# A three-part token model on one core: RoPE attention, expert network and PSUM banks laid out anew, all queues reordered

## The chip, the cores and the metric

One core of one Trainium2 chip runs the whole program. The metric is the device time of one execution in microseconds; lower is better. The engines are TensorE (PE, its weight loads shown as PEld), VectorE (DVE), ScalarE (ACT), GpSimd (POOL) and SyncE (SP), which issues the DMAs.

## The reference

64 sequences of 128 tokens, 64 features each. Everything is fp32.

```python
h = tok_mlp(coords)                          # 3 -> 16 -> 32 -> 64, layer norms and ReLU
# first attention, two groups of 32 features, per query q and key k:
Q, K, V = (ln(h) @ W.T for W in (Wq, Wk, Wv))
a = relu(sum_d relu(Q[q,d] - K[k,d]) * w_mlp[d] + b);  a = softmax_k(a)
h = h + a @ V
# RoPE attention: 4 heads of 16, 2 key/value heads, causal, T = 128
x = ln(h);  n = rmsnorm(x) * ln1
q, k, v = n @ wq.T, n @ wk.T, n @ wv.T
q, k = q*cos + rotate_half(q)*sin, k*cos + rotate_half(k)*sin
x = x + softmax(q @ k.T / 4, causal) @ v @ wo.T
# mixture of experts: 8 experts of width 170, the best two of each token weigh in
f = rmsnorm(x) * ln2;  p = softmax(f @ router.T);  wt = top2(p) / (sum + 1e-9)
out = sum_e wt[e] * (silu(f @ w1[e].T) * (f @ w3[e].T)) @ w2[e].T
h = h + (x + out)
```

## The kernel before, in words

**Stages.** A prologue (lines 408 to 448, 644 to 700, 968 to 1003) computes the token network and stores it in DRAM. Then 32 pairs of sequences pass the first attention, and 16 groups of four sequences (pairs `a` and `b`) pass RoPE attention and the experts.

**First attention, a pair.** `front_stat`, `front_norm`, `front_mm` and `front_split` normalise, transpose, project to queries and keys and split them into two halves of 16 bits (`pk`). The sum over features of relu(q-k) is taken in 8 rounds of 16 queries (`ROUNDS`, line 50, one letter a round): in a `v` round DVE writes max(q, k) for 16 queries into `ring` with one instruction (`mx`, line 1049), in a `g` round POOL does so with 16 TENSOR_SCALARs in four quarters (`pm`, line 836), in an `a` round ACT writes relu(q-k) with 16 activations (`rl`, line 733). PE adds each round up with the signs of the weights, on four groups of 32 output columns (`rnd`, lines 509 and 516); `rnd.0` takes off the keys. A round's place in `ring` serves the next pair once PE has read it. Then come `soft_m`, `soft_e`, `soft_pt`, `soft_pv` and `pair_add`.

**RoPE attention, a group.** `f_stat`, `f_norm`, `f_tr`, `f_v`; `f_q` and `f_k` project queries, turned queries, keys and turned keys, one PSUM bank each, 128 rows with half of the weights zero (line 470). DVE multiplies them by cosine and sine (lines 1008, 1009) and adds (`qe`, line 1098; `ke`, block diagonal over heads, half by DVE in line 1106, half by POOL in line 869). `f_sc` makes the scores of one sequence in its own bank `pF[n]` (line 560) and adds the mask, `f_max` the maxima and their scaled negatives (lines 1110, 1113), `f_exp` the exponentials, `f_turn` the transposes, `f_val` the values with the row sum as column 17 (line 572, the turned weights stationary), `f_weigh` divides (lines 1117, 1119), `f_yt` transposes and `f_wo` projects.

**Experts, a group.** `f_rms`, `f_x2`, `f_xs`: the normed rows in two fp16 halves, one above the other on the partitions (`xs`, `xsT`). `f_route` and `f_top` choose experts. The 8 x 170 hidden units are 11 tiles. A step `f_h.n` is four fp16 products into two banks (lines 607 to 612), Silu on ACT (line 792), a product on DVE (line 1151); even and odd steps have their own two banks. `f_e.n` is the second product of sequence n, 11 fp32 products (line 620), `f_o` weighs, `f_s` sums over the experts on POOL (lines 877 to 885), `store` writes.

**Order.** Each engine's queue is the list `ORDER[engine]`, written out. `sequence` (line 328) repeats it for each j: an item `rnd.4:b+1` is part 4 of a round for pair `b` of group j+1, `f_h.2-1` belongs to group j-1. So the items of one turn of the loop belong to different groups. Waits are semaphore counts within the parts; the helper `before` makes a part wait until the group before has freed a buffer.

```python
ROUNDS = "vvvvvgaa"
NR = len(ROUNDS) + 1
ISSUE = [0, 1, 2, 6, 3, 4, 5, 7]       # order in which PE takes the rounds
```

PSUM has 8 banks: `pT` two (one for each pair of a group), `pA` for the front, `pQ` for the prologue, `pF` four.

Of the kernel before, what the change touches and what calls it, by code (L numbers as in the profile page):

```python
# [1326 lines left out]
```

## Time and profile before

| what | us |
|---|---|
| median of three runs (lowest, highest) | 1165.87 (1164.37, 1168.31) |
| the profiled execution | 1170.24 |
| its span in the profile | 1168.5 |
| PE / DVE / ACT / POOL busy | 969.9 / 923.8 / 716.0 / 758.9 |

The profile is one execution; its time lies 1.7 us around the span. "x" is a count, `out<-in` names the tiles, a time after it is busy time or the mean of one instruction, and the bracket or the last column is idle time of the engine and what ended it. fp32 products stand as two records each. PE's records overlap: what a product costs in a row of them is the distance of the starts.

### The profile page before, as it was taken

The numbers are of one execution on the slowest core, as the hardware profiler recorded it, in microseconds if no ns is written. First come the engines' busy times: TensorE is split into PE (matmuls) and PEld (weight loads), VectorE is DVE, ScalarE is ACT, GpSimd is POOL, SyncE is SP. The second block draws the span as 40 slices with busy tenths as digits, with TensorE's granted clock in tenths as the row PEclk, the third lists the DMA queues.
The fourth block names the chain that finished last, engine by engine and source line by source line (L and its number), as shares of the span: only waits on it lengthen the run. The fifth ranks groups of instructions, "written<-read, shape, count | busy, mean of one in ns | idle before, by whom it ended". The sixth has DMA issues, their size and how long they took to land.

```text
span 1168.5 us, 21469 instructions
## 1 busy us (share of the span) xinstructions
PE 969.9 (83%) x6714; PEld 613.2 (52%) x6714; DVE 923.8 (79%) x1917; ACT 716.0 (61%) x2117; POOL 758.9 (65%) x932
## 2 busy tenths in 40 slices
PE   4456988888898888889898888998888988898867
PEld 3313636565655636465554636565554636565634
DVE  5878787878879787978879797888879787876644
ACT  3356775848385775848476775748486774846332
POOL 5488847668584957667484857668494847756221
PEclk9756789898979999897989999798989989897969
DMA  3200000000000000000000000000000000000000
GB/s 124 64 25 6 3 8 4 10 3 11 2 11 2 2 11 2 9 2 11 2 7 7 2 11 2 9 2 11 2 5 8 2 9 1 10 1 10 5 1 6
DMA packets 22714, 12.43 MB, mean 11 GB/s; under 512 B 9704, under 2 KB 22272, under 8 KB 22424
## 3 DMA queue, kind: packets, MB, share of 16 engines
q1 hardware_dynamic: 22680, 12.01, 3.6%
q8 instruction: 17, 0.28, 0.1%
q14 instruction: 17, 0.14, 0.0%
HBM read 7.81 MB, written 4.19 MB: 10 GB/s over the span
## 4 chain that ended last, share of the span: by engine, by line
PE 43%; DVE 24%; ACT 18%; issue 11%; POOL 3%; DMA 0%; DVEq 0%; ACTq 0%; SPq 0%; POOLq 0%
DVE ring L1049 8%; PE pT L509 6%; PE pF L620 5%; PE pF L470 5%; PE pT L516 5%; PE pF L572 5%; ACT ring L733 5%; DVE hh L1151 4%; PE pF L560 3%; ACT fp L762 3%; ACT sg L792 3%; PE pT L529 2%; PE pF L584 2%; POOL ring L836 2%; ACT L792 2%
## 5 line engine op out<-in xcount | busy, mean ns | idle before, releaser
L836 POOL TENSOR_SCALAR ring<-pk 128x128 f32<-128x128 f32 x512 | 411.9, 820 | 9.6 <-PE pT L509 4.0
L1049 DVE TENSOR_TENSOR ring<-pk 128x2048 f32<-128x2048 f32 x160 | 369.5, 2321 | 7.8 <-ACT pk L723 6.7
L733 ACT ACTIVATE ring<-qk 128x128 f32<-128x128 f32 x1024 | 320.1, 408 | 55.6 <-PE pT L516 55.6
L620 PE MATMUL pF<-W,hh 128*128 128x128 f32 x1408 | 168.9, 278 | 22.9 <-DVE oe L1156 12.3
L620 PEld LDWEIGHTS pF<-W,hh 128*128 128x128 f32 x1408 | 160.5, 192 | 32.2 <-DVE oe L1156 18.7
L792 ACT ACTIVATE sg<-pF 128x512 f32<-128x512 f32 x176 | 103.4, 596 | 61.2 <-PE pF L612 58.7
L509 PE MATMUL pT<-ring,sg 128*32 128x512 f16 x1536 | 126.7, 454 | 10.0 <-DVE ring L1049 5.9
L1151 DVE TENSOR_TENSOR hh<-sg,pF 128x512 f32<-128x512 f32 x176 | 117.0, 683 | 19.2 <-ACT sg L792 18.9
L877 POOL TENSOR_TENSOR o<-oe 128x512 f32<-128x512 f32 x32 | 68.2, 2132 | 88.3 <-DVE oe L1156 88.3
L753 ACT ACTIVATE fxT<-pF 128x256 f32<-128x256 f32 x16 | 6.1, 384 | 181.2 <-PE pF L536 181.2
L572 PE MATMUL pF<-vf,r 128*128 128x17 f32 x512 | 85.2, 307 | 12.2 <-ACT r L767 12.1
L572 PEld LDWEIGHTS pF<-vf,r 128*128 128x128 f32 x512 | 80.4, 243 | 23.9 <-ACT r L767 23.9
L560 PE MATMUL pF<-ke,qe 128*128 128x512 f32 x128 | 69.1, 622 | 28.1 <-issue 20.5
L607 PE MATMUL pF<-xsT,w1h 128*128 128x512 f16 x176 | 69.9, 397 | 26.7 <-ACT sg L792 26.7
L762 ACT ACTIVATE fp<-pF,fnm 128x128 f32<-128x128 f32 x256 | 72.3, 396 | 26.5 <-DVE fnm L1113 25.0
L509 PEld LDWEIGHTS pT<-ring,sg 128*32 128x32 f16 x1536 | 41.0, 106 | 87.5 <-issue 50.7
L611 PE MATMUL pF<-xsT,w3h 128*128 128x512 f16 x176 | 69.9, 397 | 17.1 <-DVE hh L1151 12.2
L847 POOL TENSOR_TENSOR frr<-fu,half 128x4 f32<-128x4 f32 x16 | 18.3, 1141 | 94.2 <-DVE fu L1085 94.2
L516 PE MATMUL pT<-ring,sg 128*32 128x512 f32 x512 | 77.6, 682 | 0.0
L608 PE MATMUL pF<-xsT,w1l 128*128 128x512 f16 x176 | 69.6, 396 | 0.0
L1110 DVE TENSOR_REDUCE fmx<-pF 128x4 f32<-128x512 f32 x64 | 44.3, 691 | 32.0 <-PE pF L562 31.8
L612 PE MATMUL pF<-xsT,w3l 128*128 128x512 f16 x176 | 68.2, 388 | 0.0
(187 smaller groups left out, 1724.5 us busy)
## 6 DMA issues: line engine op xcount, KB each, us to landing
h_scratch<-ring SPq DMA_DIRECT2D x8, 256.0 KB, 2.5
hin<-h_scratch SPq DMA_DIRECT2D x32, 64.0 KB, 1.8
h<-h_scratch SPq DMA_DIRECT2D x32, 64.0 KB, 1.8
out<-fo SPq DMA_DIRECT2D x16, 128.0 KB, 1.9
W<-wts SPq DMA_DIRECT2D x1, 1508.0 KB, 8.5
hh<-w SPq DMA_DIRECT2D x1, 1408.0 KB, 11.4
K<-kf SPq DMA_DIRECT2D x1, 276.0 KB, 2.8
W<-wts SPq DMA_DIRECT2D x1, 124.0 KB, 2.7
```

The lines of the kernel that those rows point to most:

```text
L509: last = nc.tensor.matmul(bank(s)[32 * j:32 * j + 32, :], sg16[:, 32 * r:32 * r + 32], halves(ring[:, 4 * r + j, :])[:, :, part_of], start ...
L516: last = nc.tensor.matmul(bank(s)[32 * j:32 * j + 32, :], sg32[:, 32 * r:32 * r + 32], ring[:, 4 * r + j, :], start=False, stop=n == NR - ...
L560: nc.tensor.matmul(pF[n][:], qe[:, n, :], ke[:, n, :, :].rearrange("p h t -> p (h t)"), start=True, stop=False)
L572: last = nc.tensor.matmul(pF[n][:, KW * h:KW * h + KW], fpT[n][:, h, :], vf[:, n, h * NKV // NH, :], start=True, stop=True)
L607: nc.tensor.matmul(one[:], w1h[:, n, :], xsT[:], start=True, stop=False)
L620: last = nc.tensor.matmul(pF[n % 2][:, C * e0:C * e0 + 2 * C], hh[:, t, 128 * n:128 * n + 128], w("w2")[:, P * t:P * t + P], start=t == 0, ...
L733: ins = nc.scalar.activation(ring[:, 4 * r + j, T * i:T * i + T], qk[s][:, T:2 * T], ACT.Relu, bias=qk[s][:, q:q + 1], scale=-1.0)
L762: last = nc.scalar.activation(fp[n][:, h, :], pF[n][:, T * h:T * h + T], ACT.Exp, bias=fnm[n][:, h:h + 1], scale=HD ** -0.5)
L792: nc.scalar.activation(sg[n % 2][:], pF[2 * (n % 2)][:], ACT.Silu).then_inc(S["f_sg"], 1)
L836: ins = nc.gpsimd.tensor_scalar(ring[:, 4 * r + j, T * i:T * i + T], pk[s][:, T:2 * T], ABOVE, pk[s][:, q:q + 1], ALU.min, ALU.max)
L1049: nc.vector.tensor_tensor(ring[:, 4 * r:4 * r + 4, :].rearrange("p j (i t) -> p j i t", i=4), pk[s][:, 0:T].rearrange("p (i j v) -> p v j ...
L1151: nc.vector.tensor_tensor(hh[:, n, :], sg[n % 2][:], pF[2 * (n % 2) + 1][:], ALU.mult).then_inc(S["f_hh"], 1)
```

## The change

What it does, by parts:

- **Rounds.** `ROUNDS` has four `v` rounds and two `g` rounds. The keys of a pair are copied into a PSUM bank (`pK`, `front_key`), and `mx` reads them there; the queries stay in SBUF.
- **RoPE.** A head's 32 partitions hold the 16 query features and, beside them, the 16 turned ones; the table `cs` has cosine in the one half and sine in the other. One projection for queries and one for keys (`f_qk`), each sequence half on its own 64 rows of the array; one product each on DVE (`f_qe`, `f_rk`). For the keys `f_kk` multiplies by a matrix that adds the two halves and repeats the sum; ACT writes the four diagonal blocks of `ke`. The factor 1/4 is in the query's table.
- **Heads in two banks.** The scores, turned weights and values of the four sequences alternate between the halves of `pY`. `f_val` has the values stationary, on four groups of 32 output columns, and a second set of products with ones that gives the row sums for each output; `f_weigh` takes the reciprocal of 128 columns and gives `yT` already transposed. `f_yt` falls away; `f_wo` is four products.
- **Experts.** No fp16 halves: `x2` is transposed by fp32 products into both halves of the partitions; `w1` lies in the upper and `w3` in the lower 64 rows of `wh`. A step is two fp32 products of 64 rows each. Three banks `pH` go round, so that a step waits for the Silu of the one before. The routing chain is 18 operations instead of 22, spread over the turn.
- **Prologue.** No splitting of the weights on POOL; twelve small loads more and one in two parts.
- **Order.** All five lists are new; the second half of the attention of group j-1 and the last expert steps and second products of group j-2 are in one turn.

```diff
-ROUNDS = "vvvvvgaa"
+ROUNDS = "vvvvggaa"
-ISSUE = [0, 1, 2, 6, 3, 4, 5, 7]
+ISSUE = [0, 1, 4, 6, 2, 3, 5, 7]
 ORDER["sync"]
+        "res:a+1 hin:a+3 hin:b+3 store-2 res:b+1 ",
 ORDER["tensor"]
+        "f_sc.2-1 front_norm:a+1 f_h.9-2 rnd.7:b rnd.8:b f_h.10-2 front_mm:a+1 f_sc.3-1 f_e.0-2 soft_pt:b "
+        "f_turn.2-1 soft_pv:b f_e.1-2 f_e.2-2 f_turn.3-1 f_e.3-2 front_norm:b+1 f_val.2-1 f_val.3-1 rnd.0:a+1 "
+        "front_mm:b+1 f_tr f_wo-1 f_v rnd.1:a+1 rnd.2:a+1 rnd.3:a+1 rnd.4:a+1 f_qk f_xs-1 rnd.5:a+1 f_h.0-1 "
+        "f_route-1 f_kk rnd.6:a+1 f_h.1-1 rnd.7:a+1 rnd.8:a+1 f_h.2-1 rnd.0:b+1 f_h.3-1 f_sc.0 f_h.4-1 f_sc.1 "
+        "rnd.1:b+1 rnd.2:b+1 rnd.3:b+1 f_h.5-1 rnd.4:b+1 f_turn.0 f_turn.1 soft_pt:a+1 rnd.5:b+1 f_h.6-1 "
+        "f_val.0 rnd.6:b+1 f_val.1 f_h.7-1 soft_pv:a+1 f_h.8-1 ",
 ORDER["scalar"]
+        "soft_pt:b rl.0:a+1 f_turn.2-1 f_exp.3-1 rl.1:a+1 f_turn.3-1 rl.2:a+1 rl.3:a+1 front_norm:b+1 "
+        "rl.4:a+1 rl.5:a+1 f_tr front_mm:b+1 rl.6:a+1 f_rms-1 front_split:b+1 f_v rl.7:a+1 rl.0:b+1 f_xs-1 "
+        "rl.1:b+1 f_h.0-1 f_ke f_h.1-1 rl.2:b+1 f_h.2-1 rl.3:b+1 f_h.3-1 soft_m:a+1 rl.4:b+1 f_h.4-1 f_exp.0 "
+        "f_exp.1 soft_e:a+1 f_h.5-1 f_turn.0 f_turn.1 f_h.6-1 soft_pt:a+1 rl.5:b+1 f_h.7-1 rl.6:b+1 f_h.8-1 "
+        "rl.7:b+1 f_h.9-1 front_norm:a+2 soft_m:b+1 f_h.10-1 f_route-1 front_mm:a+2 soft_e:b+1 "
+        "front_split:a+2 f_exp.2 ",
 ORDER["gpsimd"]
+        "front_stat:b+1 pm.0:a+1 pm.1:a+1 pm.2:a+1 pm.3:a+1 f_stat f_s.0-2 f_s.1-2 pm.4:a+1 f_rms-1 pm.5:a+1 "
+        "pm.6:a+1 pm.7:a+1 pm.0:b+1 pm.1:b+1 pm.2:b+1 pm.3:b+1 pm.4:b+1 front_stat:a+2 f_norm pm.5:b+1 "
+        "pm.6:b+1 pm.7:b+1 ",
...
                 elif part == "f_qk":
+                    for m in range(2):
+                        for b in range(2):
+                            rows = slice(C * b, C * b + C)
+                            last = nc.tensor.matmul(half_y(b)[:, 256 * m:256 * m + 256], ropew[rows, 2 * m, b, :],
+                                                    fxT[rows, :, :], start=True, stop=True)
+                elif part == "f_kk":
+                    nc.tensor.matmul(half_y(0), twin[:], rk[:].rearrange("p n t -> p (n t)"),
+                                     start=True, stop=True).then_inc(S["f_kk"], 1)
...
                 elif part == "f_val":
+                    for at in range(2):
+                        for h in range(NH):
+                            values = ones32[:, 0:HP] if at else vf[:, n, h * NKV // NH, :]
+                            last = nc.tensor.matmul(heads(n)[HP * h:HP * h + HP, T * at:T * at + T], values,
+                                                    fpT[n % 2][:, h, :], start=True, stop=True, skip_group_check=True)
...
                 elif part == "f_h":
+                    else:
+                        nth(pe, "f_sg", g, NT, n)
...
+                    nc.tensor.matmul(one(n)[:], wh[0:C, P * n:P * n + P], xsT[0:C, :], start=True, stop=True)
+                    nc.tensor.matmul(three(n)[:], wh[C:P, P * n:P * n + P], xsT[C:P, :],
+                                     start=True, stop=True).then_inc(S["f_h13"], 1)
...
+                elif part == "f_ke":
+                    act.wait_ge(S["f_kk"], g + 1)
+                    for h in range(NH):
+                        rows = slice(HP * h, HP * h + HP)
+                        last = nc.scalar.activation(ke[rows, :, h, :], half_y(0)[rows, :].rearrange(
+                            "p (n t) -> p n t", n=4), ACT.Copy)
...
+                elif part == "front_key":
+                    nc.vector.tensor_copy(keys(s), pk[s][:, T:2 * T]).then_inc(S["a_key"], 1)
...
-                        pk[s][:, T:2 * T].unsqueeze(1).unsqueeze(1).to_broadcast([P, 4, 4, T]),
+                        keys(s).unsqueeze(1).unsqueeze(1).to_broadcast([P, 4, 4, T]),
                         ALU.max).then_inc(S["i_mx"], 1)
...
                 elif part == "f_weigh":
+                    nc.vector.reciprocal(frd[n % 2][:], heads(n)[:, T:2 * T]).then_inc(S["f_rd"], 1)
+                    nc.vector.tensor_tensor(yT[:, n, :], heads(n)[:, 0:T], frd[n % 2][:],
                                             ALU.mult).then_inc(S["f_y"], 1)
```

## Rows read from the trace of the kernel before

**Rows 1.** The page, parts 1 and 4: busy time by engine, and the chain's shares.
```profile
PE 969.9 (83%) x6714; PEld 613.2 (52%) x6714; DVE 923.8 (79%) x1917; ACT 716.0 (61%) x2117; POOL 758.9 (65%) x932
...
PE 43%; DVE 24%; ACT 18%; issue 11%; POOL 3%; DMA 0%; DVEq 0%; ACTq 0%; SPq 0%; POOLq 0%
```

**Rows 2.** Stages: span, busy us (x count) by engine, granted clock, DMA.
```profile
core 0: us, PE busy (x) PEld busy (x) DVE busy (x) ACT busy (x) POOL busy (x), PEclk, DMA share, GB/s
500.81:568.37 67.56, 60.40 (x420) 38.00 (x414) 55.18 (x116) 43.74 (x132) 45.03 (x57) 0.87 0.02 6
533.60:547.70 14.10, 13.62 (x88) 8.92 (x91) 10.85 (x24) 10.07 (x38) 10.34 (x12) 0.52 0.07 19
```

**Rows 3.** Timeline of PE in that turn: start us, us, what, count.
```profile
502.00 5.18 PE L620 MATMUL pF<-W,hh 128*128 128x128 f32 x44 [0.46 <-DVE hh L1151]
...
514.74 3.67 PE L470 MATMUL pF<-fxT,W 128*128 128x256 f32 x16
...
519.23 1.53 PE L509 MATMUL pT<-ring,sg 128*32 128x512 f16 x24
...
550.86 0.39 PE L607 MATMUL pF<-xsT,w1h 128*128 128x512 f16 x1
551.08 0.38 PE L608 MATMUL pF<-xsT,w1l 128*128 128x512 f16 x1
```

**Rows 4.** Timeline of PE, stretch 518.30:518.37, columns as in rows 3.
```profile
518.04 0.38 PE L470 MATMUL pF<-fxT,W 128*128 128x256 f32 x1
518.35 0.64 PE L516 MATMUL pT<-ring,sg 128*32 128x512 f32 x4
```

**Rows 5.** POOL's lines, its L836 (ns min/median/max), and a piece of its timeline.
```profile
L836 POOL TENSOR_SCALAR ring<-pk 128x128 f32<-128x128 f32 x512 | 411.9, 820 | 9.6 <-PE pT L509 4.0 <-ACT pk L723 3.2 <-DMA h_scratch<-ring 2.1
...
L869 POOL TENSOR_TENSOR ke<-r 32x512 f32<-32x512 f32 x32 | 46.5, 1453 | 16.3 <-DVE r L1009 15.4
...
L836 POOL TENSOR_SCALAR ring<-pk x512: 363/372/4564, 61.9 to 1067.7; 128x128 f32<-128x128 f32 x171
...
561.36 1.42 POOL L836 TENSOR_SCALAR ring<-pk 128x128 f32<-128x128 f32 x4
```

**Rows 6.** DVE: groups by line and shape (busy us, mean ns, idle before).
```profile
L1049 DVE TENSOR_TENSOR ring<-pk 128x2048 f32<-128x2048 f32 x160 | 369.5, 2321 | 7.8 <-ACT pk L723 6.7 <-DMA h_scratch<-ring 0.8
...
L1151 DVE TENSOR_TENSOR hh<-sg,pF 128x512 f32<-128x512 f32 x176 | 117.0, 683 | 19.2 <-ACT sg L792 18.9
...
L1098 DVE TENSOR_TENSOR qe<-r 128x512 f32<-128x512 f32 x16 | 10.9, 681 | 0.0
...
L1117 DVE RECIPROCAL frd<-pF 128x4 f32<-128x4 f32 x64 | 11.1, 173 | 6.8 <-PE pF L572 6.7
...
L982 DVE RECIPROCAL prs<-psd 128x8 f32<-128x8 f32 x8 | 1.5, 189 | 0.0
...
L982 DVE RECIPROCAL prs<-psd 128x32 f32<-128x32 f32 x2 | 0.7, 348 | 1.1 <-ACT psd L655 1.1
```

**Rows 7.** ACT: groups by line and shape, columns as in rows 6.
```profile
L792 ACT ACTIVATE sg<-pF 128x512 f32<-128x512 f32 x176 | 103.4, 596 | 61.2 <-PE pF L612 58.7 <-DVE hh L1151 2.2
...
L767 ACT ACTIVATE r<-pF 128x512 f32<-128x512 f32 x64 | 41.1, 675 | 1.7 <-PE pF L567 1.2
...
L792 ACT ACT_TABLE_LOAD x16 | 20.5, 1283 | 0.3
```

**Rows 8.** Timeline of the prologue, POOL and SyncE's queue.
```profile
37.25 1.27 POOL L817 TENSOR_TENSOR ring<-ring,W 128x512 f32<-128x512 f32 x1 [6.58 <-DVE ring L988]
...
40.22 0.95 SPq L366 DMA_DIRECT2D h_scratch<-ring  x2
```

**Rows 9.** The end: L516 by line, timeline of the last expert steps.
```profile
L516 PE MATMUL pT<-ring,sg x512: 590/592/1063, 71.9 to 1077.1; 128*32 128x512 f32 x171
...
1138.05 0.59 PE L607 MATMUL pF<-xsT,w1h 128*128 128x512 f16 x1
...
1151.02 0.69 DVE L1151 TENSOR_TENSOR hh<-sg,pF 128x512 f32<-128x512 f32 x1 [0.22 <-ACT sg L792]
```

More of the change, by code:

```diff
@@ L323, in bank, with front, half_y, heads @@
             return pT[:, 512 * s:512 * s + 512]
+        def front(p, s):
+            return half_y(p) if isinstance(p, int) and p < 2 else bank(s)
+        def half_y(n):
+            return pY[:, 512 * n:512 * n + 512]
+        def heads(n):
+            return half_y((n + 1) % 2)
+        def keys(s):
+            return pK[:, T * s:T * s + T]
+        def one(n):
+            return pH[(1 + 2 * n) % 3]
+        def three(n):
+            return pH[(2 + 2 * n) % 3]
+        def mixed(n):
+            return pH[(2 * NT + 1 + n) % 3]
         def halves(x):
@@ L534, in do @@
                     pe.wait_ge(S["f_x"], g + 1)
+                    before(pe, "f_y", g, 4)
                     for i in range(2):
-                        last = nc.tensor.transpose(pF[2][:, 128 * i:128 * i + 128],
+                        last = nc.tensor.transpose(half_y(0)[:, 128 * i:128 * i + 128],
                                                    fxr[:, 2 * i:2 * i + 2, :].rearrange("p b c -> p (b c)"),
@@ L587, in do @@
                 elif part == "f_xs":
-                    pe.wait_ge(S["f_xs"], g + 1)
+                    pe.wait_ge(S["f_xf"], g + 1)
+                    if not (isinstance(g, int) and g == 0):
+                        pe.wait_ge(S["f_oe"], g * 4 - 2)
                     for b in range(4):
-                        last = nc.tensor.transpose(pF[1][:].bitcast(F16)[:, 128 * b:128 * b + 128],
-                                                   xs[:, b, :, :].rearrange("p a c -> p (a c)"), hc("ident"))
+                        for rows in (slice(0, C), slice(C, P)):
+                            last = nc.tensor.matmul(pH[0][rows, 128 * b:128 * b + 128], x2[:, b, :], k("ident"),
+                                                    start=True, stop=True, skip_group_check=True)
                     last.then_inc(S["f_xst"], 1)
@@ L595, in do @@
                     for b in range(4):
-                        dst = pF[2][:, NE * b:NE * b + NE]
-                        nc.tensor.matmul(dst, xsT[:, 128 * b:128 * b + 128], wrh[:], start=True, stop=False)
-                        last = nc.tensor.matmul(dst, xsT[:, 128 * b:128 * b + 128], wrl[:], start=False, stop=True)
+                        last = nc.tensor.matmul(pH[0][:, NE * b:NE * b + NE], xsT[0:C, 128 * b:128 * b + 128],
+                                                w("router")[0:C, :], start=True, stop=True)
                     last.then_inc(S["f_lg"], 1)
                 elif part == "f_h":
-                    one, three = pF[2 * (n % 2)], pF[2 * (n % 2) + 1]
+                    if n == 0:
+                        pe.wait_ge(S["f_xsT"], g + 1)
+                        before(pe, "f_oe", g, 4)
+                    else:
+                        nth(pe, "f_sg", g, NT, n)
                     if n == 1:
@@ L711, in do @@
                     act.wait_ge(S["a_tr"], p + 1)
-                    nc.scalar.activation(xT[:], pA[:, 384:512], ACT.Copy).then_inc(S["a_xT"], 1)
+                    nc.scalar.activation(xT[:], front(p, s)[:, 384:512], ACT.Copy).then_inc(S["a_xT"], 1)
                 elif part == "front_mm":
@@ L761, in do @@
                     for h in range(NH):
-                        last = nc.scalar.activation(fp[n][:, h, :], pF[n][:, T * h:T * h + T], ACT.Exp,
-                                                    bias=fnm[n][:, h:h + 1], scale=HD ** -0.5)
+                        last = nc.scalar.activation(fp[n % 2][:, h, :], heads(n)[:, T * h:T * h + T], ACT.Exp,
+                                                    bias=fnm[n][:, h:h + 1])
                     last.then_inc(S["f_p"], 1)
@@ L789, in do @@
                         nth(act, "f_hh", g, NT, n - 1)
-                    elif n == 0:
-                        act.wait_ge(S["f_ms"], g + 1)
-                    nc.scalar.activation(sg[n % 2][:], pF[2 * (n % 2)][:], ACT.Silu).then_inc(S["f_sg"], 1)
+                    nc.scalar.activation(sg[n % 2][:], one(n)[:], ACT.Silu).then_inc(S["f_sg"], 1)
             for p in range(2):
```

365 lines of the change are left out of this document (164 added, 201 removed), and 25 rows, old and new, of the table ORDER.

## The prediction

> **What bounds the kernel now.** I read the page's busy shares and chain first: TensorE (PE) is busy 83% and VectorE (DVE) 79% of the span, and the chain that ended last changes hands all the time: PE 43%, DVE 24%, ScalarE (ACT) 18%, issue 11% [rows 1]. No engine alone is the bound; queues in fixed order hand work to each other. So I went on to one steady turn of the loop, which makes one group of four sequences. It takes 67.56 us, and in it PE is busy 60.4, DVE 55.2, ACT 43.7 and GpSimd (POOL) 45.0 us [rows 2]. Sixteen such turns are 1081 of the 1168.5 us.
>
> PE's 60.4 us hide two things. The granted clock is 0.87 in the mean of the turn, and 0.52 in one stretch of 14.1 us, which is the lower level of 1.2 GHz [rows 2]: if PE held all up, (1 - 0.87) x 67.56 = 8.8 us a turn. And a record is longer than its pitch: by the starts, at full clock, an fp16 128x512 product is 0.215 us, so the four of an expert step 0.87; three fp16 rounds 1.36 (1.53 less 0.17 of the last record); the second expert product of a sequence pair 44 records in 5.2, 0.118 each, as loads of 128 columns set it; the projections 16 records in 3.6 [rows 3]. Eight fp32 records on four column groups take from 518.35 to 519.23 us, 0.88 [rows 3, 4]; one fp32 product of 512 columns has two of them in series, 0.87. One turn is then: scores 4 x (0.87 + 0.22) = 4.3, transposes 3.3, values of both attentions 5.6, front 1.6, rounds 2 x (7 x 0.45 + 2 x 0.88) = 9.9, expert products 9.5 and 10.4, projections 3.6, the rest 1.6: 49.8 us. Clock and waits make up the others.
>
> POOL's row is the most telling. Its TENSOR_SCALAR takes 372 ns in the median, 363 at least, but 820 in the mean and 4564 at most, two of DVE's 2.3 us maxima; beside a DVE product with one operand in PSUM four take 1.42 us [rows 5, 6]. So the maxima, both operands in SBUF, hold POOL up, by 32 x 0.45 = 14 us a turn.
>
> **The change, part by part, a turn each.**
>
> *DVE.* One VectorE round less per pair: 2 x 2.32 = 4.6 off. Rotation: four products, `qe` and two of `ke`, by 0.68 each, 4.8, become two products, 1.4: 3.4 off. `fnm` falls away, 4 x 0.17; the two `xs` operations, 0.7 by half of 0.68 each; some four small ones of the routing, 0.8. That is 10.2 [rows 6]. Added: the two key copies into PSUM have no row; they lie between the 0.17 of 4 columns and the 0.68 of 512. I take 0.3 each, nearer in width to the first. The maximum with keys in PSUM has no row either: 128x512 takes 683 ns with a PSUM operand and 681 without, so I leave it at 2.32; four such short ones, 2.73, are the upper bound, 8 x 0.41 = 3.3 more. The reciprocal grows from 4 to 128 columns. The rows at 8 and 32 columns, 189 and 348 ns, give 6.6 ns a column, so 0.99 us; 4 x (0.99 - 0.17) = 3.3, and 0.3 for the wider product behind it [rows 6]. Sum: 55.2 - 10.2 + 4.2 = 49.2 us.
>
> The Trainium skill's VectorE: DVE Perf Modes, section First, the fixed hardware budget, has the reciprocal divide with a repeat count of 8. At 8 cycles a column it would be about 1.1 us, half a microsecond a turn over the slope of the rows.
>
> *POOL.* Twice the TENSOR_SCALARs, 64. Freed of the maxima they take 0.37 each, 23.8, where 32 took 26.2 in the mean. `ke` goes, 2.9: about 41 us with shorter pauses [rows 5]. Not freed, 64 x 0.82 = 52, and POOL comes to 69 us.
>
> *ACT.* Four `ke` copies come in, up to 0.68 each, 2.7; `yT` goes, 0.4. Silu's table is loaded once a turn, and so is Exp's again, 1.28 each. In the new order exponentials stand between `f_h.4` and `f_h.5`, so four loads, 2.6 more [rows 7]. Sum 43.7 + 4.9 = 48.6 us.
>
> *PE.* The projections fall from 16 records to 8, 1.0 if halves overlap (-2.6), and `f_kk` adds 0.87. An expert step becomes two fp32 products, each with 64 rows of the array. If the row halves run together, it stays at 0.87. The nearest row is on columns: four fp32 products on four column groups start within the same 0.01 us [rows 4]. So I take the halves as parallel; 2 x 0.87 is the upper bound. The values' loads of 128 columns, 0.9 a sequence, become 32 columns on four groups, 0.5 (-1.6). `f_xs` and `f_route` become fp32, 0.9 each, +1.3; `wo` +0.4, `yt` -0.2. Sum 48.0. A change of tile shape costs 0.08 us in the one place where I can read it: the last projection starts 0.31 before the round behind it, its pitch is 0.23 [rows 3, 4]. Some 22 more changes, half of them under waits: 0.9.
>
> *Waits and order.* The engines now carry 41 to 49 us, where DVE had 55; the turn comes out of the queues. I laid PE's new queue end to end with these pitches and looked each wait up in the other queues. It waits for exp.2, behind the pair's `soft_e`, 0.9; before `f_tr` for all four `f_y`, that is two 1 us reciprocals behind `f_val.3`, 2.3; in `f_qk` and `f_xs` for `vf` and the norm over POOL, 1.1; in `f_h.0` for `xsT`, 0.7; in `f_h.2`, `.3` and `.6` for Silu behind `f_ke`, ring rounds and a table load, 2.2; in `soft_pt`, 0.6. Together 7.8: 48.0 + 0.9 + 7.8 = 56.7 us at full clock. The new chain through three banks is serial, 0.87 + 0.2 + 0.60 + 0.05 = 1.72 us a step; rounds and scores put between the steps cover it. `mx` now waits for the key copy too, with nothing urgent behind it. In POOL's queue `f_s` waits for `f_o.3` with `pm.4` behind it, which `rnd.7` needs: by my order about 2 us in hand. On SyncE `res:b` now stands behind a store that waits for that same `f_s`; a load lands in 2 us and is wanted half a turn later.
>
> *Clock.* The low stretch follows on the scores and turns with their waits, which the new order breaks up, and PE is asked for 48 of 61 us rather than 49.8 of 67.6. I take half of the loss, 4.3; bounds 0 and 8.8. **The turn: 61.0 us**, bounds 56 and 65.
>
> *Ends.* Up to 62 us nothing is gained or lost: 13 more loads lengthen SyncE's queue by some 6 us, under a wait to 40.2; POOL is rid of the weight splitting and yet waits for DVE, as before it waited 6.6 us [rows 8]. Were that cover gone, it would cost the 6. The rounds end at 1077, 1015 us for 16 turns, 66 less than 16 x 67.56, because the first turns are light; in proportion that shrinks by 6. Behind them are 91 us. There nothing covers the steps: 11 take 13.0 us now, 1.18 each, 1.72 after, 6 more, and a deeper pipeline, 3 [rows 9].
>
> **Sum.** 16 x (67.56 - 61.0) = 105, less 6 and 9: 90 us off the profiled execution's 1170.24 us, 1080. The median of the runs, 1165.87, is 4.4 below that execution, so **1076 us**.
>
> **The rivals.**
> *Row halves don't run together* (slower). Place: `f_h` and `f_qk`. Price 11 x 0.87 + 1.0 = 10.6 us of PE, of which waits take in some 1.5: turn 70, tail 9 longer, 1229 us. It decides from the point where a step takes 1.4 us instead of 0.87, since then 16 turns eat the 90. For it: no row shows row halves. Against: column groups are fully parallel. 0.08.
> *Keys in PSUM don't free POOL.* Turn 70 us, 1220 us. Against: 1.42 us for four beside a product that reads PSUM. 0.04.
> *Low clock through the attention.* If the short bursts keep PE at 1.2 GHz for 27 us a turn, 13.5 us, the turn is 70, 1220 us; at 20 us of it no gain is measured. That 14 us run low now is for it, the denser queue against. 0.08.
> *Each change of tile shape drains the array.* A drain is bounded by what a record has beyond its pitch, 0.38 - 0.215 = 0.17 us [rows 3]; 22 x 0.17 = 3.7 instead of 0.9: turn 64, 1124 us, and up to 1150 where `pm.4` comes late as well. 0.16. The Trainium skill's TensorEngine Tiling, Key Properties, states that changing the tiling mode drains the engine. The trace's 0.08 us is less than a full drain by this bound.
> *Better than laid out*: full clock, turn under 58, below 1028 us. 0.07.
>
> **How the numbers follow.** The forecast (turn 58 to 63) has 0.57. Range 1020 to 1150, turns of 57.5 to 65.5: little is left out below, the slower cases above. Under 0.3% a measurement of this kernel can't be told from no change. Faster: 0.57 + 0.16 + 0.07 = 0.80. Same 0.03 and slower 0.17 share the other three.
>
> **What would show it.** Right: TENSOR_SCALAR on POOL under 0.45 us in the mean; the two products of an expert step within 0.9 us; reciprocals of 1 us; four table loads a turn; a turn of 58 to 64 us. Wrong: steps of 1.7 us on PE; POOL's mean above 0.7; a granted clock near 0.5 for over a third of a turn; Silu ending most of PE's idle time.

## The result, and the profile after

Median of four runs: **1028.5 us** (1024.2 to 1033.6) against 1165.1 for the kernel before (four runs); ratio 0.8825, 95% interval 0.8776 to 0.8874. The forecast was faster, 1076 us, range 1020 to 1150: the sign held, the time lies in the range, and the gain was 137 us where 90 were summed up. The range held in part by luck: the turn came out below the forecast's own bounds, and a longer tail took a part of that back (see below). The profiled execution took 1031.1 us with a span of 1029.3.

The page of the changed kernel, parts 1 and 4, beside [rows 1]:

```profile
PE 904.0 (88%) x7354; PEld 518.6 (50%) x7354; DVE 811.9 (79%) x1681; ACT 785.2 (76%) x2196; POOL 594.7 (58%) x1411
...
PE 33%; ACT 29%; POOL 15%; issue 12%; DVE 8%; SPq 1%; DMA 1%; POOLq 0%; ACTq 0%; DVEq 0%
```

One turn and the stretches behind the last rounds of the changed kernel (span, then busy time and count of PE, PEld, DVE, ACT and POOL, granted clock, DMA share, GB/s), beside [rows 2]:

```profile
515.55:570.54 54.99, 52.21 (x457) 30.18 (x455) 48.05 (x101) 47.81 (x136) 36.21 (x89) 1.00 0.03 7
896.70:960.00 63.30, 52.41 (x321) 31.38 (x318) 28.78 (x81) 28.54 (x64) 11.33 (x16) 0.84 0.01 3
960.00:980.00 20.00, 13.70 (x133) 12.07 (x132) 6.18 (x11) 5.17 (x16) 7.02 (x10) 0.84 0.04 8
980.00:1000.00 20.00, 15.23 (x36) 5.17 (x35) 5.44 (x12) 4.18 (x7) 0.00 (x0) 0.50 0.00 0
1000.00:1029.30 29.30, 19.38 (x104) 13.11 (x100) 7.71 (x22) 3.90 (x6) 5.81 (x8) 0.67 0.03 5
```

In this turn PE is full but for 2.8 us, with a granted clock of 1.00, that is 2.4 GHz all the time (two of the 13 turns measured below take 56.3 us at 0.97). Behind the rounds the clock is low. The groups by line and shape (busy us, mean ns, idle before), beside [rows 5 to 7]:

```profile
L868 POOL TENSOR_SCALAR ring<-pk 128x128 f32<-128x128 f32 x1024 | 362.6, 381 | 19.9 <-ACT pk L754 15.9 <-DMA h_scratch<-ring 2.1 <-PE pT L534 1.9
...
L1072 DVE TENSOR_TENSOR ring<-pk,pK 128x2048 f32<-128x2048 f32 x128 | 291.1, 2278 | 0.8 <-DMA h_scratch<-ring 0.4
...
L1128 DVE RECIPROCAL frd<-pY 128x128 f32<-128x128 f32 x64 | 60.7, 949 | 15.4 <-PE pY L604 15.4
...
L824 ACT ACT_TABLE_LOAD x31 | 39.8, 1283 | 0.5
...
L794 ACT ACTIVATE ke<-pY 32x512 f32<-32x512 f32 x64 | 37.7, 589 | 2.8 <-PE pY L583 2.2
...
L818 ACT ACT_TABLE_LOAD x16 | 20.5, 1283 | 0.3
...
L800 ACT ACT_TABLE_LOAD x15 | 19.2, 1283 | 0.3
...
L1064 DVE COPY pK<-pk 128x128 f32<-128x128 f32 x32 | 9.2, 288 | 1.8 <-ACT pk L754 1.3
```

PE's timeline of the same turn (start us, us, what, count, idle before), beside [rows 3]: an expert step with its two row halves, and the values.

```profile
525.74 0.43 PE L604 MATMUL pY<-fpT,vf 128*32 128x128 f32 x8
525.99 0.40 PE L604 MATMUL pY<-fpT,ones 128*32 128x128 f32 x8
...
529.46 0.44 PE L561 MATMUL pY<-K,fxr 128*128 128x128 f32 x2 [1.32 <-DVE yT L1130]
...
533.58 1.13 PE L577 MATMUL pY<-fxT,W 64*128 64x256 f32 x8
535.00 1.09 PE L619 MATMUL pH<-K,x 128*64 128x128 f32 x16 [0.29 <-DVE x L1143]
...
536.78 0.69 PE L639 MATMUL pH<-xsT,wh 64*128 64x512 f32 x1
536.79 0.69 PE L640 MATMUL pH<-xsT,wh 64*128 64x512 f32 x1
537.32 0.59 PE L639 MATMUL pH<-xsT,wh 64*128 64x512 f32 x1
537.33 0.59 PE L640 MATMUL pH<-xsT,wh 64*128 64x512 f32 x1
537.75 0.95 PE L625 MATMUL pH<-W,xsT 64*128 64x8 f32 x8
538.63 1.13 PE L583 MATMUL pY<-rk,twin 128*128 128x512 f32 x2
```

**Where the time came from.** The first pair's products start at about 63 us in both kernels. The last round ends at 1077 us before and 897 after: 180 us less. Behind it lie 91.4 us before and 132.6 after: 41 more. 180 - 41 = 139, the difference of the two spans.

The distance from one start of `f_kk` to the next gives the turn of the changed kernel: 55.23 us in the mean of 13 turns (207.44 to 925.37 us). For the kernel before, three turns in a row show what one window could not:

```profile
524.85:592.41 67.56, 60.40 (x415) 38.01 (x415) 55.17 (x115) 43.74 (x131) 45.02 (x58) 0.87 0.02 6
592.41:658.14 65.73, 57.07 (x414) 36.67 (x415) 54.91 (x115) 43.30 (x131) 45.56 (x58) 0.92 0.02 6
658.14:722.82 64.68, 55.72 (x415) 34.98 (x415) 54.78 (x115) 43.32 (x131) 45.43 (x58) 0.95 0.02 6
```

They repeat with a period of three, mean 65.99 us. The window of [rows 2] was the longest, with the lowest clock. So a turn gained 10.8 us, not 12.3.

### The profile page after: what moved, and what is told of

Its sections match the earlier page's. It is cut to its first block, busy times and chain, and to the rows that moved or that the text cites. A ratio compares the mean times of both kernels' runs of the same rounds, so it can differ in the third digit from the quotient of the medians.

```text
span 1029.3 us, 23048 instructions
## 1 busy us (share of the span) xinstructions
PE 904.0 (88%) x7354; PEld 518.6 (50%) x7354; DVE 811.9 (79%) x1681; ACT 785.2 (76%) x2196; POOL 594.7 (58%) x1411
## 4 chain that ended last, share of the span: by engine, by line
PE 33%; ACT 29%; POOL 15%; issue 12%; DVE 8%; SPq 1%; DMA 1%; POOLq 0%; ACTq 0%; DVEq 0%
PE pH L639 14%; POOL ring L868 6%; ACT ring L764 5%; ACT sg L824 5%; ACT att L776 3%; ACT ke L794 3%; ACT fp L800 3%; PE pH L649 3%; ACT L824 3%; PE pT L534 3%; POOL o L898 2%; PE pT L541 2%; ACT L800 2%; PE pH L619 2%; PE pY L590 2%
## 5 line engine op out<-in xcount | busy, mean ns | idle before, releaser
L868 POOL TENSOR_SCALAR ring<-pk 128x128 f32<-128x128 f32 x1024 | 362.6, 381 | 19.9 <-ACT pk L754 15.9
L1072 DVE TENSOR_TENSOR ring<-pk,pK 128x2048 f32<-128x2048 f32 x128 | 291.1, 2278 | 0.8 <-DMA h_scratch<-ring 0.4
L639 PE MATMUL pH<-xsT,wh 64*128 64x512 f32 x352 | 211.7, 683 | 24.1 <-ACT sg L824 17.6
L640 PE MATMUL pH<-xsT,wh 64*128 64x512 f32 x352 | 211.8, 683 | 0.0
L649 PE MATMUL pH<-W,hh 128*128 128x128 f32 x1408 | 167.9, 278 | 1.7 <-DVE hh L1156 1.4
L649 PEld LDWEIGHTS pH<-W,hh 128*128 128x128 f32 x1408 | 163.6, 194 | 9.3 <-DVE hh L1156 9.0
L1156 DVE TENSOR_TENSOR hh<-sg,pH 128x512 f32<-128x512 f32 x176 | 119.9, 681 | 59.9 <-ACT sg L824 59.4
L824 ACT ACTIVATE sg<-pH 128x512 f32<-128x512 f32 x176 | 105.1, 597 | 68.3 <-PE pH L640 65.7
L639 PEld LDWEIGHTS pH<-xsT,wh 64*128 64x128 f32 x352 | 54.8, 195 | 122.4 <-ACT sg L824 95.3
L1128 DVE RECIPROCAL frd<-pY 128x128 f32<-128x128 f32 x64 | 60.7, 949 | 15.4 <-PE pY L604 15.4
L800 ACT ACTIVATE fp<-pY,fnm 128x128 f32<-128x128 f32 x256 | 71.4, 383 | 0.2
L590 PE MATMUL pY<-ke,qe 128*128 128x512 f32 x128 | 71.4, 640 | 0.1
L640 PEld LDWEIGHTS pH<-xsT,wh 64*128 64x128 f32 x352 | 54.8, 195 | 0.0
```

Source lines behind the costliest of these rows:

```text
L590: nc.tensor.matmul(heads(n), qe[:, n, :], ke[:, n, :, :].rearrange("p h t -> p (h t)"), start=True, stop=False)
L639: nc.tensor.matmul(one(n)[:], wh[0:C, P * n:P * n + P], xsT[0:C, :], start=True, stop=True)
L640: nc.tensor.matmul(three(n)[:], wh[C:P, P * n:P * n + P], xsT[C:P, :], start=True, stop=True).then_inc(S["f_h13"], 1)
L649: last = nc.tensor.matmul(mixed(n)[:, C * e0:C * e0 + 2 * C], hh[:, t, 128 * n:128 * n + 128], w("w2")[:, P * t:P * t + P], start=t == 0, ...
L800: last = nc.scalar.activation(fp[n % 2][:, h, :], heads(n)[:, T * h:T * h + T], ACT.Exp, bias=fnm[n][:, h:h + 1])
L824: nc.scalar.activation(sg[n % 2][:], one(n)[:], ACT.Silu).then_inc(S["f_sg"], 1)
```

## The experiments

A turn is always the distance of the same instruction, `f_kk` or `f_sc.0`, in the mean of some twelve turns of one profile, if not said otherwise. A ratio is to the kernel before, measured beside the run; from one series to the next that kernel's median lay between 1164.7 and 1168.5 us, so two changed kernels of different series that lie less than some 4 us apart can't be told apart. Runs 7 and 8 edit the kernel before, run 11 builds on 9 and run 12 on 11, all others edit the changed kernel. "Theory A" and "theory B" are those of the expectation that stands in front of each result.

**1. Keys from SBUF again.**

```diff
-                        keys(s).unsqueeze(1).unsqueeze(1).to_broadcast([P, 4, 4, T]),
+                        pk[s][:, T:2 * T].unsqueeze(1).unsqueeze(1).to_broadcast([P, 4, 4, T]),
```

> The changed kernel with one edit: the maxima of VectorE read the keys from SBUF again (the copy into PSUM stays). Theory A, keys in PSUM are what frees POOL: TENSOR_SCALAR on POOL goes from 381 ns in the mean back towards the 820 of the kernel before, 64 a turn take 52 us instead of 24, POOL's turn is 36 + 28 = 64 us and POOL bounds it: turn 65 to 70 us, 1180 to 1260 us. Theory B, POOL was slow for another reason (its place beside PE's reads of the ring): mean stays under 0.45 us, 1029 us within 1%.

The copy of the keys into PSUM stays in. 1122.5 us, ratio to before 0.9619 (0.9579 to 0.9658). POOL's group, columns as above:

```profile
L868 POOL TENSOR_SCALAR ring<-pk 128x128 f32<-128x128 f32 x1024 | 559.6, 563 | 18.4 <-ACT pk L754 16.3 <-DMA h_scratch<-ring 2.1
```

Theory A in kind: the same instructions go from 381 to 563 ns in the mean, and the longest takes 4578 ns instead of 613. Its size was too high, 563 and not 820. The 820 ns were of the kernel before, where ten maxima a turn stand beside 32 of POOL's instructions; here eight stand beside 64. Counted by the maximum, the loss is nearly the same: (559.6 - 362.6) / 128 = 1.5 us here, (411.9 - 196.1) / 160 = 1.3 us in the kernel before by run 7.

POOL gets to 51 to 54 us of turns of 58.2 and 61.3 us in alternation (mean 59.7, +4.5). So it is not the bound. PE now waits 3.5 us a turn for `yT`, the values divided by their row sums: POOL is late with `frr`, so DVE's `fxr` (the normalised rows that PE transposes in `f_tr`) waits 1.0 us for it, then takes 2.36 us instead of 1.18 (589.81 us) beside POOL's sums, and the reciprocals stand behind it in DVE's queue. Reading the keys from PSUM is worth 94 us in the new kernel.

**2. Both expert products on the same 64 rows.**

```diff
-                    nc.tensor.matmul(three(n)[:], wh[C:P, P * n:P * n + P], xsT[C:P, :],
+                    nc.tensor.matmul(three(n)[:], wh[0:C, NT * P + P * n:NT * P + P * n + P], xsT[0:C, :],
```

> The changed kernel with w1 and w3 both in the upper 64 rows of the array and the same hidden states as moving data, so that the two products of a step cannot run beside each other. Theory A, the two row halves run in parallel now: the step's four records start one after the other, 0.43 us apart by their pitch of before's fp32 records, a step takes 1.9 instead of 1.0 us; 11 x 0.9 = 10 us a turn more on PE, less some 2.8 us of waits it may take in: turn 61 to 65 us, 1125 to 1190 us. Theory B, the records of 536.78 and 536.79 us only look parallel and the halves share the array: no change, 1029 us within 1%.

1211.1 us, ratio 1.0392 (1.0311 to 1.0473), slower than the kernel before. A step in PE's timeline:

```profile
554.54 1.12 PE L639 MATMUL pH<-xsT,wh 64*128 64x512 f32 x2
555.50 1.02 PE L640 MATMUL pH<-xsT,wh 64*128 64x512 f32 x2
556.45 0.64 PE L534 MATMUL pT<-ring,sg 128*32 128x512 f16 x8
```

Theory A: a step takes 1.9 us instead of 1.0, and the turn 64.9 us (+9.6). So the row halves do run in parallel, and the price of this rival, some 10 us of PE a turn, was right. One turn of it, columns as in [rows 2]:

```profile
552.92:617.79 64.87, 62.95 (x455) 34.59 (x455) 47.96 (x100) 47.89 (x136) 36.06 (x89) 0.97 0.02 6
```

The total overran the expectation mostly because the steps behind the rounds are not covered: there it costs another 48 us (span less end of rounds, 181 against 133). The rounds also start some 5 us later.

**3. The values in the old form.**

```diff
-                    for at in range(2):
-                        for h in range(NH):
-                            values = ones32[:, 0:HP] if at else vf[:, n, h * NKV // NH, :]
-                            last = nc.tensor.matmul(heads(n)[HP * h:HP * h + HP, T * at:T * at + T], values,
-                                                    fpT[n % 2][:, h, :], start=True, stop=True, skip_group_check=True)
+                    for h in range(NH):
+                        nc.tensor.matmul(heads(n)[:, HP * h:HP * h + HP], fpT[n % 2][:, h, :],
+                                         vf[:, n, h * NKV // NH, :], start=True, stop=True)
...
```

> The changed kernel with the product of weights and values in the form of before (turned weights stationary, 128 columns loaded, the values moving), the row sums left in the new form; its values land transposed, so what the output holds of the attention's values is left out of the computation. Theory A, the short moving side of that product (17 columns before, 32 here) is what let the granted clock fall before: a stretch at 0.5 comes back in the turn, clock 0.85 to 0.95 in its mean, turn 58 to 62 us, 1080 to 1140 us. Theory B, the clock is held by the denser queue as a whole: clock stays at 0.98 or above, and only 16 records with loads of 128 columns (0.118 each against 0.055) cost some 0.5 us a sequence, 2 us a turn at most: 1029 to 1062 us.

1062.7 us, ratio 0.9107 (0.9064 to 0.915). Turn 57.0 us with a clock of 1.00: theory B. In this queue, products of 32 moving columns behind loads of 128 don't by themselves bring the clock down (the kernel before had 17 columns). The form costs 1.0 us a sequence instead of 0.24, 3.1 a turn where theory B had put 2 at most. Of these 3.1 us 1.8 reach the turn: PE's wait of 1.3 us before `f_tr` is gone in this run.

**4. Two table loads more.** One `Exp` of one column before `f_h.8` on ACT, so that Exp's table and then Silu's are loaded once more each.

> The changed kernel with one exponential of a single column put between two Silus on ACT: two table loads of 1.28 us a turn more, and nothing else. Theory A, ACT is on the path at that place (Silu ends PE's waits in the expert steps): turn +2.6 us, 1070 us. Theory B, the rounds on PE between the steps take it in: less than +0.5 us a turn, 1029 to 1037 us.

1076.7 us, ratio 0.9217 (0.9168 to 0.9265). Theory A, and a little more: turn 58.0 us (+2.8 for 2.6). Two turns of it:

```profile
501.67:560.14 58.47, 53.85 (x455) 30.61 (x455) 48.20 (x100) 50.55 (x139) 36.07 (x89) 0.97 0.03 7
560.14:617.06 56.92, 52.29 (x456) 30.23 (x455) 48.11 (x100) 50.57 (x139) 36.08 (x89) 1.00 0.03 7
```

A turn at full clock takes 1.7 us more, and one where the clock falls as well 3.2 more.

**5. Silu's table earlier.** One Silu of one column before `f_turn.3`.

> The changed kernel with one Silu of a single column put into ACT's queue before f_turn.3, where ACT idles 2.8 us a turn, so that the load of Silu's table (1.28 us, once of its two times a turn) comes there and no longer before the first expert step's Silu. Theory A, as two loads more cost 2.9 us a turn, every load counts: 1.0 to 1.3 us a turn off, 1008 to 1014 us. Theory B, behind f_h.0 PE has the route and f_kk to do and the load is hidden there: within 0.3 us a turn, 1024 to 1033 us.

1032.2 us (1022.9 to 1039.5), ratio 0.8857 (0.8823 to 0.889), turn 55.05: theory B. Two loads more before `f_h.8` cost about their length, the clock's share included (run 4). One less before the first Silu gives nothing: there PE works on without a gap, through `f_route`, `f_kk` and a round, from 536.78 to 540.25 us, where `f_h.1` starts.

**6. Five maxima on DVE, one round on POOL**, in the changed kernel.

```diff
-ROUNDS = "vvvvggaa"
-ISSUE = [0, 1, 4, 6, 2, 3, 5, 7]
+ROUNDS = "vvvvvgaa"
+ISSUE = [0, 1, 5, 6, 2, 3, 4, 7]
```

> The changed kernel with the split of the rounds of before, five on VectorE and one on POOL (queues adjusted to it). Theory A, taking DVE below PE is a main part of the gain: DVE rises by 2 x 2.3 = 4.6 to 52.8 us of a turn of 55.2, stands level with PE's 52.2, and with fixed queues they can't both be full: turn 58 to 61 us, 1070 to 1120 us. Theory B, PE alone sets the turn and DVE has the slack: turn under 56.5 us, under 1050 us.

1090.9 us, ratio 0.9347 (0.9319 to 0.9374), turn 59.4 (+4.2): theory A. DVE is at 52.0 us, while POOL falls from 36 to 25. PE waits 1.5 us a turn for `rk`, 1.3 for `yT` and 0.7 for `hh`, all DVE's:

```profile
507.60:566.77 59.17, 53.86 (x455) 30.52 (x455) 52.02 (x104) 48.10 (x136) 24.74 (x54) 0.96 0.03 7
566.77:627.06 60.29, 56.42 (x455) 31.44 (x455) 52.02 (x104) 47.66 (x135) 24.72 (x54) 0.92 0.03 7
```

**7. The kernel before with keys in PSUM**, nothing else.

```diff
+                    nc.vector.tensor_copy(pQ[:, T * s:T * s + T], pk[s][:, T:2 * T]).then_inc(S["a_key"], 1)
...
-                        pk[s][:, T:2 * T].unsqueeze(1).unsqueeze(1).to_broadcast([P, 4, 4, T]),
+                        pQ[:, T * s:T * s + T].unsqueeze(1).unsqueeze(1).to_broadcast([P, 4, 4, T]),
```

> The kernel before with one part of the change alone: the keys of each pair copied into the PSUM bank of the prologue, and VectorE's maxima reading them there. Theory A, this frees POOL (32 TENSOR_SCALARs a turn from 820 to 370 ns, 14 us a turn), but POOL had slack (3% of the chain), so the time falls by at most 2%: 1145 to 1166 us. Theory B, POOL's late quarters are on the path by way of the round after: 4 us a turn or more, under 1110 us. Theory C, two copies more and a wait cost DVE 0.6 us a turn: 1170 to 1178 us.

1158.6 us, ratio 0.9938 (0.9917 to 0.9958). POOL's group there, beside [rows 5]:

```profile
L836 POOL TENSOR_SCALAR ring<-pk 128x128 f32<-128x128 f32 x512 | 196.1, 399 | 16.9 <-ACT pk L723 11.4 <-PE pT L509 3.2 <-DMA h_scratch<-ring 2.1
```

Theory A. 216 us of POOL's busy time go and the kernel gains 0.6%, 7 us; its turns stay 67.5, 65.9 and 64.6. In the old order POOL's time was not what the turn waited for. That the copy earns its place by the second round that it lets POOL take is the likely reading. It isn't shown by itself, since no run has the second round without the new order.

**8. The kernel before with fillers on PE.**

```diff
                 elif part == "f_val":
+                    for _ in range(2):
+                        nc.tensor.matmul(pQ[:], identb[:], maskb[:].unsqueeze(1).to_broadcast([P, NH, T]),
+                                         start=True, stop=True)
```

> The kernel before with two filler products (identity by mask, 0.22 us each at full clock, into the prologue's bank) before each product of weights and values: 8 a turn, 1.7 us of PE. Theory A, the low clock behind these products comes from PE's thin use and each turn loses 6.8 us by it (14.1 us at 0.52): if the fillers hold the clock up, 3 to 5 us a turn are won, 1085 to 1120 us. Theory B, the low clock lies beside work of DVE that bounds the turn: clock up, but time within 1% of 1165. Theory C, the fillers don't move the clock: 1170 to 1195 us.

1158.5 us, ratio 0.9915 (0.9885 to 0.9944). Two turns of it:

```profile
720.24:787.53 67.29, 59.95 (x422) 36.74 (x423) 55.01 (x115) 43.46 (x131) 45.02 (x58) 0.90 0.02 6
787.53:851.70 64.17, 55.80 (x422) 34.97 (x423) 54.54 (x115) 43.41 (x131) 45.58 (x58) 0.97 0.02 6
```

Nearest to theory B. The fillers raise the clock: 0.93 in the mean of the three turns from 522.60 us on, where the kernel before has 0.91, and 0.97 from 788 us on. The turns at 0.97 take 64.2 us. Against the turn of 67.3 at 0.90, the clock's loss, (1 - clock) x length, is 4.8 us less, and the turn 3.1 us shorter. Yet even at 0.97 the steady turns of the old order stay above 64. So the clock explains a few us of a turn, not the eleven.

**9. Another pair of banks for the steps behind the rounds.** In the last two groups even steps use the two banks of the first attention.

```diff
+        def pair_of(g, n):
+            if late(g):
+                return (bank(0), bank(1)) if n % 2 == 0 else (pH[1][:], pH[2][:])
+            return one(n)[:], three(n)[:]
...
-                    else:
+                    elif not late(g):
                         nth(pe, "f_sg", g, NT, n)
```

> The changed kernel where the steps of the last two groups alternate between the two banks that the first attention has left (even steps) and two of the three banks pH (odd steps), so that a step waits for the one two before it and no longer for the Silu of the one before. Theory A, the serial chain of product, Silu and product is what a step costs in the tail (2.77 us at low clock, 22 steps behind the last rounds): the last group's steps fall to 1.2 to 2.1 us, 11 x 1 us, those of the group before by some half of that: 10 to 18 us off, 1011 to 1019 us. Theory B, the low clock costs the time whatever the order: products at 1.2 GHz take 2.0 us a step, less than 9 us off in the last group and none before: 1020 to 1029 us.

1011.4 us, ratio 0.8674 (0.8635 to 0.8713). Two stretches of the last group's steps:

```profile
978.30:984.00 5.70, 5.70 (x14) 2.19 (x16) 2.20 (x5) 1.28 (x3) 0.00 (x0) 0.50 0.00 0
984.00:993.00 9.00, 7.23 (x28) 1.81 (x26) 5.47 (x12) 4.54 (x8) 0.00 (x0) 1.00 0.00 0
```

The total lies in theory A's range, but both effects are in it. At 1.2 GHz a step now takes 1.7 us (980.17 to 981.87) where it took 2.77: that is the broken chain. Behind 984 us, after steps without a wait, the clock is up again, and a step takes 1.28. Behind the rounds the mean clock is 0.88 over 110.6 us, so (1 - clock) x length falls from 33 to 13 us. How much of the 17 us belongs to each isn't separated.

**10. Fillers in the same steps**, two before each wait for Silu, on the changed kernel and without the banks of run 9.

> The changed kernel with two products more (0.215 us each at full clock, into a bank that nobody reads) before each expert step of the last two groups, in front of its wait for Silu. Theory A, the granted clock falls there because PE idles 0.7 us a step: with fillers it stays up, the product of a step takes 1.05 instead of 2.03 us and the step 1.75 instead of 2.77: 11 us off in the last group and up to 6 before and behind, 1012 to 1020 us. Theory B, the clock doesn't follow this idle time: the fillers take 0.43 us each at low clock, hidden in part under Silu: 1026 to 1036 us.

1018.3 us, ratio 0.8737 (0.8702 to 0.8771): theory A; here the chain of a step is left as it was. Two of the last group's steps, first of the changed kernel, then with fillers:

```profile
999.28 1.22 PE L639 MATMUL pH<-xsT,wh 64*128 64x512 f32 x1 [0.70 <-ACT sg L824]
...
1002.05 1.22 PE L639 MATMUL pH<-xsT,wh 64*128 64x512 f32 x1 [0.70 <-ACT sg L824]
```

```profile
988.40 0.69 PE L648 MATMUL pH<-xsT,wh 64*128 64x512 f32 x1 [0.16 <-ACT sg L833]
...
989.46 0.61 PE L641 MATMUL pT<-maskb,identb 128*128 128x512 bf16 x2
990.22 0.69 PE L648 MATMUL pH<-xsT,wh 64*128 64x512 f32 x1 [0.16 <-ACT sg L833]
```

2.77 us a step become 1.82, although each does 0.43 us of work more. Without fillers PE idled 0.70 us of each 2.77, and its clock stayed at 1.2 GHz; with them it idles 0.16 and is at 2.4.

**11. The order behind the rounds**, on top of run 9. For the last two turns alone:

```diff
+LATE = {
+    "tensor": (("f_e.2-2 f_turn.3-1 f_e.3-2 ", "f_turn.3-1 "), ("f_val.3-1 rnd.0:a+1", "f_val.3-1 f_e.2-2 rnd.0:a+1"),
+               ("f_wo-1 f_v ", "f_wo-1 f_v f_e.3-2 ")),
+    "gpsimd": (("f_s.1-2 pm.4:a+1 f_rms-1 ", "f_rms-1 f_s.1-2 pm.4:a+1 "),),
+    "vector": (("f_o.2-2 f_norm f_o.3-2 f_weigh.2-1 f_weigh.3-1 ", "f_norm f_weigh.2-1 f_weigh.3-1 f_o.2-2 "),
+               ("f_x2-1 ", "f_x2-1 f_o.3-2 ")),
+}
...
```

It needs a second buffer for `res` of group 14, and the last `f_e.0` goes to the keys' bank.

> tail_banks with the order of the last two turns changed too: the second expert products f_e.2 and f_e.3 of the group before stand behind f_val.3 and behind f_wo, where PE waits for the reciprocals (2.2 us) and for x2 (3.4 us), sums and residual are ordered to fit, and the last f_e.0 takes each hidden tile as it comes (1.4 us). Theory A, these waits are PE's own and are filled: 4 to 7 us off in each of two turns, and the clock falls less: 1011.4 less 6 to 13, 998 to 1005 us. Theory B, the chain runs over DVE and POOL and the moved products only push it: within 2 us of tail_banks, 1009 to 1013 us.

**994.4 us**, ratio 0.8531 (0.8508 to 0.8554), the fastest of all. Its last 38 us:

```profile
950.00:988.30 38.30, 27.55 (x197) 19.52 (x195) 15.85 (x39) 11.03 (x23) 10.57 (x16) 0.98 0.04 8
```

Theory A, and somewhat beyond its 998 us. In run 9 PE waited 2.2 us for `yT` and 3.4 us for `x` (966.50 and 971.54 us); the second products now fill the first and leave 0.9 us of the other. With the waits the low clock goes too: 0.98, where the changed kernel has 0.50 and 0.67 in its last two windows.

**12. The same move in every turn**, on top of run 11. `f_val.2` and `f_val.3` before `f_e.3` on PE; on DVE both `f_weigh` and `f_o.3` before `mx.1`, `f_wo` before `mx.2`.

> tail_order with the same move in every turn: f_val.2 and f_val.3 stand before f_e.3 on PE, and on DVE the two f_weigh before f_o.3 and the maximum mx.1, and f_wo before mx.2. Theory A, PE's wait of 1.3 us before f_tr (for the two 0.95 us reciprocals, which stand at the end of a full stretch of DVE) is time of the turn, and x2, the rms and x's transposes come 0.7 us earlier with it: turn 53.8 to 54.5 us, 994 less 10 to 20: 974 to 984 us. Theory B, DVE is full from f_o.1 to f_x2, so whatever is put first, mx.1 or mx.2 now comes late for its round: the wait moves from f_tr to rnd.2 or rnd.5, within 0.3 us a turn, 989 to 999 us.

1016.6 us, ratio 0.8727 (0.871 to 0.8743): 22 us worse than run 11, turn 56.9 instead of 55.0. A miss for both theories. Its timelines of PE, ACT and DVE:

```profile
548.52 1.14 PE L605 MATMUL pY<-fxT,W 64*128 64x256 f32 x8 [2.32 <-ACT vf L822]
```

```profile
547.87 0.49 ACT L788 ACTIVATE pk<-top 128x256 f16<-128x256 f32 x1 [2.33 <-DVE top L1090]
548.23 0.25 ACT L822 ACTIVATE vf<-pY 128x128 f32<-128x128 f32 x1
```

```profile
543.76 0.41 DVE L1171 TENSOR_TENSOR x<-fx,pY 128x256 f32<-128x256 f32 x1
544.93 0.42 DVE L1177 TENSOR_TENSOR res<-rx,pY 128x256 f32<-128x256 f32 x1 [0.75 <-POOL fo L940]
545.27 2.28 DVE L1106 TENSOR_TENSOR ring<-pk,pK 128x2048 f32<-128x2048 f32 x1
547.46 0.29 DVE L1090 TENSOR_SCALAR top<-qk 128x256 int32<-128x256 int32 x1
```

The wait before `f_tr` is gone, and a longer one has come in a place that no round is concerned with: `front_split` on DVE now stands behind the maximum `mx.2`, and that behind `res`, which waits for POOL's sum; ACT's `front_split` waits for it, and behind that, in ACT's queue, stands the 0.25 us copy of `vf` for which PE's `f_qk` waits.

## Why the prediction was right or wrong

**What held, and what by luck.** The sign, the parallel row halves, the freed POOL, the reciprocal and the table loads came as laid out. The forecast of the turn did not: 55.2 us, where 61.0 was put with bounds of 56 and 65, and 58 to 64 was named as a sign of being right. In the turn, the rival "better than laid out" (full clock, under 58 us, given 0.07) is what happened, and the total missed its 1028 us by half a microsecond only because the tail was much longer than put. Sorted by the terms of the sum, the turns gave 16 x (65.99 - 55.23) = 172 us where 105 were put, the first turns, lighter than the rest, added 8 where 6 were taken off, and the tail cost 41 instead of 9: +67, +14 and -32, together the 49 us between 139 and 90. Two large errors of opposite sign kept the time in the range.

**Right, with their numbers.** The row halves run together: two products of a step start 0.01 us apart (run 2 settles it). A step takes 0.97 to 1.06 us, a little over the 0.9 named as a sign. Keys in PSUM free POOL: 381 ns where 370 were put, POOL 36 us a turn against 41 (runs 1 and 7 settle it). The rival fell with that; its turn of 70 was overpriced, 59.7 in run 1. The reciprocal takes 949 ns where 990 were put. The estimate of 1.1 us, worked out from the repeat count of 8 in the Trainium skill's page VectorE: DVE Perf Modes, section First, the fixed hardware budget, is further off than the slope of the rows. Four table loads a turn of 1283 ns; `ke` copies of 589 ns; DVE 48.1 us against 49.2, ACT 47.8 against 48.6.

**The step that failed most: the clock in the turn.** "I take half of the loss, 4.3": it is nothing, the clock is 1.00 in the turn. That alone takes 61.0 to 56.7 us, and the measured turn is 55.2. Why the clock holds stays open. The new form of the values is not the reason (run 3). Where PE waits more, as in runs 1, 4 and 6, the clock comes down to 0.92 to 0.97 in many turns, and where waits are filled (runs 10 and 11), it goes up; that PE idles only 2.8 us a turn fits. But idle time alone doesn't settle it: in run 2 PE idles 1.9 us a turn, less than here, and seven steady turns in a row are at 0.97.

**PE's work and its waits were both off, in opposite directions.** 48.0 + 0.9 of work and 7.8 of waits were summed; the trace has 52.2 us busy and 2.8 idle. The wait for `yT` is 1.3 of the 2.3, those on Silu 0.4 of 2.2. The work is 3.3 more. Some 2 us of it show at items that stand alone among others of another tile shape, which cost more than their pitch: `f_kk` 1.05 us from start to start where 0.87 were put, an expert step 0.97 to 1.06 instead of 0.87, `f_xs` 1.02 instead of 0.9. So 0.08 us for a change of shape was too little, and what the rival said, up to 0.17 each, is nearer. The Trainium skill's TensorEngine Tiling (Array Packing), section Key Properties, states that changing the tiling mode drains the engine. The 0.10 to 0.19 us here allow that, without showing it. How much of it is the drain and how much the load of weights in front wasn't separated.

**One turn was taken for all.** The base of 67.56 us was the longest of three; the mean is 65.99. The 66 us put down to light first turns were partly this: it is 41, and 49 after. With the right base the same working gives 16 x (66.0 - 61.0) = 80, less 3 for the first turns and 9 for the tail: 68 us of gain, 1098 us. So the wrong base alone made the forecast 22 us better than its own terms, and hid a part of the turn's error.

**The tail: 9 us put, 41 measured.** The prediction gave the clock no term here. The steps' chain of 1.72 us was near at full clock (1.82 at 952.74 us), but the last group's steps run at 1.2 GHz: 2.77 us each, and 11 steps cost 30 us instead of 19. The clock stays low for 41 us, columns as in [rows 2]:

```profile
973.70:1014.70 41.00, 29.93 (x85) 12.70 (x86) 10.81 (x30) 10.16 (x17) 1.22 (x2) 0.50 0.00 0
```

From the windows above, (1 - clock) x length is 10 + 3 + 10 + 10 = 33 us behind the rounds, against some 12 before, so the clock accounts for about 21 of the 41 us. The rest wasn't split further. A part of it is the "deeper pipeline, 3": a turn without rounds, that still holds the attention of the last group beside the experts of the one before, takes 58.5 us from one `f_sc.2` to the next (892.93 to 951.46), longer than a full turn of the loop, since the steps no longer have rounds between them. Run 9 took 17 us of this back and run 11 another 17; 96 us are then left behind the rounds, at a clock of 0.99.

**What decides the turn now.** The prices: 10.7 us more on PE cost 9.6 (8.0 in its turns of 63.2 us at full clock); 2.6 on ACT before `f_h.8` cost 2.8; 4.0 on DVE cost 4.2, although POOL had 11 less to do; 15 to 18 on POOL, with 1.6 on DVE beside them, cost 4.5. PE is the bound, yet DVE and ACT, at 87% of the turn, have no slack at the places tried, while a load before `f_h.0` was free (run 5). So the 16 x 10.8 us can't be shared out by parts: in the new order undoing the keys loses 94 us and undoing the split 62, while in the old order the keys alone give 7. That the order and the parts carry each other is argued from this. A run of the old parts in the new order wasn't made, nor one that takes back the new RoPE projections or the shorter routing alone.

## What to carry to other kernels

Measure a loop over several turns before taking one as the base: here they repeat with period three. Price the end of a pipelined loop by itself: in this kernel each wait there cost its length, and the products around it then ran at half speed; two other banks and a new order, which put the loop's own delayed work into the waits, gave 34 us. When a wait is removed by moving items in a fixed queue, follow every item that is passed, through all engines, as small copies stand behind waits for others (run 12). And when a forecast's total holds, check its terms: here the total hid an error of the turn and one of the tail.
